# Horizontal scan stage: x2's statistics as two ScalarE passes, its residual add on GpSimd

### What is the reference?

```python
def _gn(v, G=16, eps=1e-5):
    g = v.reshape(B_, G, C_ // G, H_, W_)
    m = jnp.mean(g, axis=(2, 3, 4), keepdims=True)
    s = jnp.var(g, axis=(2, 3, 4), keepdims=True)
    return ((g - m) / jnp.sqrt(s + eps)).reshape(v.shape)

def _L1_conv_ref(inp, weights, conv_w, conv_b):      # inp: (16, 32, 256, 256) f32
    # out[0] = x[0]; out[i] = relu(w[i-1] * out[i-1] + x[i]), in four directions
    ctx = jnp.concatenate([lc, rc, uc, dc], axis=1)
    out = jnp.einsum('bkhw,ck->bchw', ctx, conv_w) + conv_b[None, :, None, None]
    return jnp.maximum(out, 0.0)

x = x + _L0_conv_ref(_gn(x), ...)
x = x + _L1_conv_ref(_gn(x), ...)                    # gives x2
x = x + _L2_conv_ref(_gn(x), ...)                    # needs mean and variance of x2
```

### Which lines change?

VectorE no longer adds x_in to y and no longer runs the batch-norm statistics; its program in this phase is the scans and resets, and a handful of small operations at the end of the phase. A new GpSimd program does the add, 256 times, on the same tiles. ScalarE runs two more passes over y for each chunk, Identity and Square with bias minus the old mean, each with a sum over the row into `sums`; their full-size outputs go as scratch to the PSUM bank that the chunk's mixing has left. Mean and variance are made from the sums at the end. TensorE's next use of that PSUM bank now waits for the second of the two passes, and the loads of x_in wait for GpSimd's add where they waited for the statistics.

```diff
-                        sp.wait_ge(stat, b * NCH + k + 1)
+                        sp.wait_ge(added, b * NCH + k + 1)
                         sp.dma_start(x_in[:, k % 4, :], part(x1, b, k)).then_inc(x_full[k % 4], 16)
...
                 def store(b, k):
-                    act.wait_ge(added, b * NCH + k + 1)
+                    act.wait_ge(added, b * NCH + k + 5)
                     act.dma_start(part(x2, b, k), y[:, k % 2, :]).then_inc(y_out[k % 2], 16)
+
+                def count(b, k):
+                    if k == 0:
+                        act.activation(neg[:, :], norm[:, bass.ds(b, 1), 2], ACT.Copy, scale=-1.0).then_inc(neg_ready, 1)
+                        act.wait_ge(neg_ready, b + 1)
+                    seen = ps[:, k % 4, :, :].rearrange("p k n -> p (k n)")
+                    act.activation(seen, y[:, k % 2, :], ACT.Identity, bias=neg[:, 0:1],
+                                   accum_out=sums[:, bass.ds(b, 1), 0, k]).then_inc(summed, 1)
+                    act.wait_ge(summed, b * NCH + k + 1)
+                    act.activation(seen, y[:, k % 2, :], ACT.Square, bias=neg[:, 0:1],
+                                   accum_out=sums[:, bass.ds(b, 1), 1, k]).then_inc(stat, 1)
...
                             rectify(b - 1, NCH - 2 + k)
+                        if k >= 3:
+                            count(b, k - 3)
+                        elif not first:
+                            count(b - 1, NCH - 3 + k)
...
-                def add(b, k):
-                    m = b * NCH + k
-                    dve.wait_ge(evac, m + 5)
-                    dve.tensor_tensor(y[:, k % 2, :], y[:, k % 2, :], x_in[:, k % 4, :], ALU.add).then_inc(added, 1)
-                    dve.wait_ge(added, m + 1)
-                    if k == 0:
-                        dve.wait_ge(agg_done, 2 * b + 1)
-                    for i in range(2):
-                        last = dve.bn_stats(bns[:, 2 * k + i, :], y[:, k % 2, i * 512:(i + 1) * 512])
-                    last.then_inc(stat, 1)
...
                         scan_chunk(dve, n, xn[:, k % 2, :], [gt[:, d, k * LE:(k + 1) * LE] for d in range(2)],
                                    S[:, k % 2, :, :], M[:, k % 2, :, :], step)
-                        if k >= 2:
-                            add(b, k - 2)
-                        elif not first:
-                            add(b - 1, NCH - 2 + k)
-                            if k == 1:
-                                aggregate(b - 1)
...
+            @block.gpsimd
+            def _(pool):
+                pool.sem_inc(added, 4)
+                with pool.Fori(0, NB) as b:
+                    for k in range(NCH):
+                        pool.wait_ge(evac, b * NCH + k + 5)
+                        pool.tensor_tensor(y[:, k % 2, :], y[:, k % 2, :], x_in[:, k % 4, :], ALU.add).then_inc(added, 1)
...
                         pe.wait_ge(pb_full[k % 2], b * (8 * NCH) + 16 * (k // 2 + 1))
-                        pe.wait_ge(evac, n + 1)
+                        pe.wait_ge(stat, n + 1)
```

More of the change, by code:

```diff
@@ L842, in horizontal_phase @@
         S, M = sb("S", [P, 2, 2, LE]), sb("M", [P, 2, 2, LE])
-        coef = sb("coef", [P, 3])
-        bns = sb("bns", [P, 2 * NCH, 6])
-        agg = sb("agg", [P, 2])
+        coef, neg = sb("coef", [P, 3]), sb("neg", [P, 1])
+        sums, total = sb("sums", [P, NB, 2, NCH]), sb("total", [P, NB, 2])
+        square = sb("square", [P, NB])
         ps = mem.enter_context(nc.psum_tensor("ho_ps", [P, 4, 2, 512], F32))
         sem = lambda n: phase_sem(nc, mem, ("ho_" + n))
-        passed = sem("passed")
         y_out = [sem(f"y_out{i}") for i in range(2)]
@@ L852, in horizontal_phase @@
         x_full, pb_full = [sem(f"x_full{i}") for i in range(4)], [sem(f"pb_full{i}") for i in range(2)]
-        xn_ready, step, mixed, evac, added, stat, agg_done = (sem("xn_ready"), sem("step"), sem("mixed"), sem("evac"), sem("added"), sem("stat"), sem("agg"))
+        xn_ready, step, mixed, evac, added, stat, neg_ready = (sem("xn_ready"), sem("step"), sem("mixed"), sem("evac"), sem("added"), sem("stat"), sem("neg"))
+        closing, summed = sem("closing"), sem("summed")
         part = lambda a, b, k: a[b].rearrange("c (q r) w -> (c q) (r w)", q=Q)[:, k * LE:(k + 1) * LE]
@@ L880, in _ @@
                 act.sem_inc(xn_ready, 1)
+                act.sem_inc(stat, 4)
                 for out in y_out:
@@ L921, in _ @@
                     store(NB - 1, k - 1)
+                    count(NB - 1, k - 1)
                     rectify(NB - 1, k)
                 store(NB - 1, NCH - 1)
+                count(NB - 1, NCH - 1)
                 for out in y_out:
@@ L928, in _ @@
             def _(dve):
-                dve.sem_inc(agg_done, 1)
-                dve.sem_inc(stat, 4)
                 dve.sem_inc(step, 16)
-                def add(b, k):
-                    m = b * NCH + k
-                    dve.wait_ge(evac, m + 5)
-                    dve.tensor_tensor(y[:, k % 2, :], y[:, k % 2, :], x_in[:, k % 4, :], ALU.add).then_inc(added, 1)
-                    dve.wait_ge(added, m + 1)
-                    if k == 0:
-                        dve.wait_ge(agg_done, 2 * b + 1)
-                    for i in range(2):
-                        last = dve.bn_stats(bns[:, 2 * k + i, :], y[:, k % 2, i * 512:(i + 1) * 512])
-                    last.then_inc(stat, 1)
[L945 to L949, removed]
                 def image(b, first):
@@ L969, in _ @@
                     image(b, False)
-                for k in (NCH - 2, NCH - 1):
-                    add(NB - 1, k)
-                aggregate(NB - 1)
+                N = float(QR * W)
+                dve.wait_ge(stat, NB * NCH + 4)
+                ch = Chain(dve, closing)
+                ch.then(dve.tensor_reduce(total[:, :, :], sums[:, :, :, :], AX.X, ALU.add))
+                ch.then(dve.tensor_scalar(total[:, :, :], total[:, :, :], 1.0 / N, None, ALU.mult))
+                ch.then(dve.tensor_tensor(mv[:, :, 0], norm[:, :, 2], total[:, :, 0], ALU.add))
+                ch.then(dve.tensor_tensor(square[:, :], total[:, :, 0], total[:, :, 0], ALU.mult))
+                ch.then(dve.tensor_tensor(mv[:, :, 1], total[:, :, 1], square[:, :], ALU.subtract))
+            @block.gpsimd
[5 more added lines that the diff above has]
+                        pool.tensor_tensor(y[:, k % 2, :], y[:, k % 2, :], x_in[:, k % 4, :], ALU.add).then_inc(added, 1)
             @block.tensor
```

### What did one profiled run look like?

The page is one execution under the profiler, slowest core; times in us unless marked ns, Lnnn a source line. Parts: engine busy times, 40 slices in busy tenths (PEclk is TensorE's granted clock), DMA queues, the critical chain, the costliest instruction groups (busy, mean ns, idle before and its releaser), DMA issues. The chain is left out here.

```text
span 11647.9 us, 229194 instructions
## 1 busy us (share of the span) xinstructions
PE 9051.3 (78%) x94534; PEld 4448.5 (38%) x94534; DVE 8483.7 (73%) x8708; ACT 3344.1 (29%) x2364; POOL 392.1 (3%) x661
## 2 busy tenths in 40 slices
PE   8778858888888688888888887888885777777776
PEld 4543323333333233333333334555452334343343
DVE  7567779999999899999999993222225666666664
ACT  4310024444444221211111111111113444444442
POOL 0001100000000000000000000000000010110011
PEclk9889979999999899999999998889997888888888
DMA  9699978888888544444444446677663777777777
GB/s 323 204 280 349 320 176 222 221 228 227 227 227 227 186 162 132 132 133 132 133 131 134 132 132 155 166 174 173 171 168 100 168 174 174 170 173 167 174 176 166
DMA packets 1665137, 2158.91 MB, mean 185 GB/s; under 512 B 699347, under 2 KB 1305750, under 8 KB 1638934
## 3 DMA queue, kind: packets, MB, share of 16 engines
q1 hardware_dynamic: 1443094, 1600.93, 52.5%
q0 software_dynamic: 77568, 277.40, 7.7%
q10 hardware_dynamic: 143872, 272.68, 7.3%
HBM read 1457.07 MB, written 693.64 MB: 185 GB/s over the span
## 5 line engine op out<-in xcount | busy, mean ns | idle before, releaser
L1174 PE MATMUL dw_ps<-dw_tile,dw_diag 32*32 32x512 f32 x36864 | 1366.6, 648 | 316.8 <-issue 294.5
L699 PE MATMUL ve_ps<-ve_S,held_w_dir 128*128 128x512 f32 x2048 | 1143.5, 642 | 496.8 <-DVE ve_S L685 492.7
L1127 DVE BATCH_NORM_STATS2 dw_bns<-dw_out 128x6 f32<-128x512 f32 x512 | 316.5, 681 | 1317.4 <-ACT dw_out L1195 1317.4
L674 DVE TENSOR_TENSOR_SCAN ho_S<-ho_gate,ho_xn 128x1024 f32<-128x1024 f32 x512 | 1141.5, 2272 | 89.6 <-ACT ho_xn L906 48.4
L674 DVE TENSOR_TENSOR_SCAN ve_S<-ve_gate,ve_xn 128x1024 f32<-128x1024 f32 x512 | 1145.5, 2279 | 72.7 <-DMA ve_gate<-gates 46.0
L1174 PEld LDWEIGHTS dw_ps<-dw_tile,dw_diag 32*32 32x32 f32 x36864 | 861.4, 107 | 821.2 <-issue 615.7
L699 PE MATMUL ho_ps<-ho_S,held_w_dir 128*128 128x512 f32 x2048 | 1149.7, 645 | 0.0
L680 DVE TENSOR_TENSOR_SCAN ho_M<-ho_gate,ho_S 128x1024 f32<-128x1024 f32 x512 | 1145.3, 2279 | 0.7
L680 DVE TENSOR_TENSOR_SCAN ve_M<-ve_gate,ve_S 128x1024 f32<-128x1024 f32 x512 | 1145.3, 2279 | 0.0
L700 PE MATMUL ve_ps<-ve_M,held_w_neg 128*128 128x512 f32 x2048 | 1112.4, 626 | 0.0
L700 PE MATMUL ho_ps<-ho_M,held_w_neg 128*128 128x512 f32 x2048 | 1108.4, 624 | 0.0
(11 more groups left out here) (169 smaller groups left out, 10137.9 us busy)
## 6 DMA issues: line engine op xcount, KB each, us to landing
ve_gate<-gates SPq DMA_DIRECT2D x518, 512.0 KB, 5.9
sp_xin<-x SPq DMA_DIRECT2D x128, 1024.0 KB, 9.2
iv_xin<-x SPq DMA_DIRECT2D x128, 1024.0 KB, 11.9
x<-iv_xin POOLq DMA_DIRECT2D x128, 1024.0 KB, 9.2
ve_img<-x SPq DMA_DIRECT2D x64, 2048.0 KB
pb<-ve_img SPq DMA_DIRECT2D x64, 2048.0 KB
ho_x_in<-x SPq DMA_DIRECT2D x256, 512.0 KB, 4.0
ho_pb_in<-pb SPq DMA_DIRECT2D x256, 512.0 KB
```

The lines of the kernel that those rows point to most:

```text
L674: dve.tensor_tensor_scan(flat(S[:, d, :], r), flat(gate[d], r), flat(xn, r), 0.0, ALU.mult, ALU.add).then_inc(step, 1)
L699: nc.tensor.matmul(out, w_pos[:, first + d, :], S[:, d, e], start=(d == 0 and extra is None), stop=False)
L1127: last = dve.bn_stats(bns[:, s * Q + q, :], out[:, s % 4, q, :])
L1174: last = nc.tensor.matmul(ps[C * j:C * j + C, s, q, :].rearrange("p (r w) -> p r w", w=W), diag[C * q:C * q + C, u, n, :], tile[C * q:C * ...
```

### What were the times without the change?

| | |
|---|---|
| time, median of 3 runs | 11635.5 us (11633.04 to 11642.94) |
| the profiled execution | 11649.67 us, span 11647.9 us |
| TensorE clock granted, mean | 0.89 of full speed |
| busy over the span | PE 78%, VectorE (DVE) 73%, ScalarE (ACT) 29%, GpSimd (POOL) 3% |
| busy in 6000 to 6400 us, inside the horizontal phase | PE 323.86 us, DVE 391.47 us, ACT 79.85 us, POOL 0.00 us; PE clock 0.93 |

### What happened to the run time?

New time over old: 1.0086, so slower.

The changed kernel takes 11734.9 us (median, 11728.55 to 11752.71) against 11637.82 us before: a ratio of 1.0086, 95% interval 1.0068 to 1.0103, about 97 us slower. That is beyond the upper end of the predicted range, 11695 us, and the kernel became slower where a gain was forecast.

A forecast was written before the change was run, and what follows sets the result against it. VectorE was taken to bound the horizontal phase at 11.87 us a chunk; 9.34 us of scans and resets plus 2.3 us for the add in line saved 0.23 us, times 256 is 59 us, giving 11577 us, range 11000 to 11695.

The forecast's parts named there:

- VectorE bounds the phase: Horizontal phase: VectorE sets the pace at 11.87 us a chunk, of which add and statistics take 2.46 us.
- an add that costs VectorE nothing: Horizontal phase: GpSimd's add overlaps freely, 648 us go, about 10990 us; given one chance in five.
- The two ScalarE passes stay off the path: Horizontal phase, ScalarE: with two more passes, four at 1.24 us make 5 us a chunk, off the path.
- Add and scans exclude each other, and the add goes in line: Horizontal phase: GpSimd's add and VectorE's scans exclude each other; the add adds 2.3 us a chunk, from 1.84 to 2.76.
- That a scan waits while the add runs: Horizontal phase: add and scans each read two SBUF tiles, so a VectorE scan waits during GpSimd's add, about 2.3 us.
- TensorE needs 8.84 us a chunk and would follow: Horizontal phase: TensorE at its faster pace needs 8.84 us a chunk, so it follows VectorE at 9.34 us.
- The sum, 9.34 + 2.3 = 11.64 us a chunk: Horizontal phase: VectorE's scans and resets plus GpSimd's add in line, 0.23 us a chunk less than before, 59 us in all.
- The strongest way to slower: Horizontal phase: GpSimd's add takes three streams' 2.76 us in line with the scans, 12.10 us a chunk, about 11695 us.

### Why was the prediction wrong?

The main cause: GpSimd's add holds VectorE's scans and column copies up. This hold is 2.1 us a chunk, which takes back most of the 2.5 us saved. And where the add falls by itself, two holds hit one chunk and none the next, so that TensorE's mixing outlasts every second chunk and VectorE waits for it, 235 us in all. With the add left out the kernel took 11000 us (0.944 of before), with each add made to wait until VectorE begins a new chunk's S scans 11546 us (0.990), as the change had it 11735 us (1.0086). By these ratios the hold costs 4.6% and the place where it falls another 1.8%, and 1.8% is more than the 1.0% that was left.

- VectorE bounds the phase, and its add and statistics are worth about 2.5 us a chunk: right. A chunk took 11.87 us before and 9.43 us with the add left out, and the forecast for an add that costs VectorE nothing, about 10990 us, was met by the 11000 us (one run) of that kernel.
- The two ScalarE passes stay off the path: right. They measured 1.11 and 1.12 us, each followed by 0.19 us to read the sum out. With the add back on VectorE and both passes in place the kernel took 11278.6 us, 3.3% less than before, and VectorE waited 2.1 us in all for the mixing.
- Add and scans exclude each other, and the add goes in line: right, with the size near. 2.3 us was forecast from a range of 1.84 to 2.76, and 2.08 us measured where each add was made to start with the scans. The Trainium skill, "SBUF — State Buffer", section "Who interferes with whom", has VectorE's second input, where both lie in SBUF, come through an interface shared with GpSimd's reads. The trace agrees: a pair of scans with two SBUF inputs takes 6.58 us beside an add, 4.46 us without one.
- That a scan waits while the add runs: right, but not all that waits. The column copies, 4 elements each, were held as well, up to 2251 ns in place of 165 (median). They stand directly in front of TensorE's start on a chunk. The same section counts copies among the instructions that can take the shared interface, in their 2-port modes; the 2251 ns fit that, and no run here shows the mode in which these copies ran.
- TensorE needs 8.84 us a chunk and would follow, so that VectorE never waits for it: this is the step that failed. 8.84 us was read from a chunk at full pace. In the changed kernel TensorE stands idle 5.2 us in every second chunk, then begins at about half its pace (granted clock 0.84 in the 11 us from there, 1.00 in the next 8.4 us), and that chunk's mixing takes 10.4 us. The trace of the kernel before had such chunks too; this one lasts from 6130.27 to 6140.81, 10.5 us:

```profile
6130.27 1.81 PE L696 MATMUL ho_ps<-ho_pb_in,keep_ident 128*128 128x512 f32 x2 [4.49 <-DVE ho_S L685]
...
6139.79 1.02 PE L700 MATMUL ho_ps<-ho_M,held_w_neg 128*128 128x512 f32 x2
```

  There it was hidden under 11.87 us of VectorE. Now it faces a VectorE chunk without a hold, 9.39 us, and the rest is a wait: 1.44 us in the chunk looked at, 235 us in the whole phase, 0.92 us a chunk. The forecast had put this wait at nothing. Without it the 12.26 us a chunk would be 11.34 us, under the 11.64 us forecast.
- The sum, 9.34 + 2.3 = 11.64 us a chunk, treated the hold as spread evenly. Spread evenly by one more wait on GpSimd, a chunk took 11.45 us and the kernel was 1.0% faster. Left to fall where it did, a chunk took 12.26 us: 0.39 us more than before, times 256, is 100 us, and 97 us were measured.
- The strongest way to slower was named as a longer add, 2.76 us in line with the scans. It was the wrong one: the hold, 2.08 us, was shorter than forecast, and the time still came out above the range.

What was not separated: how much of the 1.44 us would go if TensorE began at full pace with the holds as uneven as they are. By the rows, 10.4 us less the two slow pairs' extra (1.86 + 1.52 - 2 x 0.86 = 1.66 us) is 8.7 us, under the 9.39 us of VectorE, so the wait should vanish; this is worked out, not run. And the one more wait on GpSimd did two things at once: it spread the holds evenly, and it freed the copies in front of TensorE's start. That the even spread is what counts is argued from the traces: with it a mixing of 10.5 us still occurred and cost no wait, as VectorE's chunk took 11.45 us. A kernel with the hold in the copies of every chunk was not run.

### What carries over to other kernels?

Work moved from VectorE to GpSimd is not off the path merely because the engine is another: here scans that read two SBUF tiles, and copies that read one, were held while GpSimd's add ran, and 2.1 us of the 2.5 us saved came back in line. The move that paid was the other one, the statistics to ScalarE: with it alone the kernel was 3.3% faster than before. Where two engines alternate on double buffers, compare them chunk by chunk, not by the mean: a hold that fell twice in one chunk and not in the next cost more than one hold in each, as the second engine's slowest chunk (10.4 us) then met the first one's shortest (9.39 us). A delay to a fixed place may be worth more than an early start; here one more wait was worth 1.8%.

### What did the runs show of the hardware that was not expected?

- The recorded span of the GpSimd add was no measure of what it cost VectorE. The same add is recorded with a minimum of 2338 ns and a mean of 3379 ns in the changed kernel, and with a mean of 4023 ns where it was made to start with the scans; it held VectorE up for 2.08 us there. The rows fit a span that begins with a wait for VectorE's instruction under way. In the kernel where adds start with the scans (second S scan and add, start us, duration us):

```profile
6006.92 4.37 DVE L674 TENSOR_TENSOR_SCAN ho_S<-ho_gate,ho_xn 128x1024 f32<-128x1024 f32 x1
6004.80 4.34 POOL L980 TENSOR_TENSOR ho_y<-ho_y,ho_x_in 128x1024 f32<-128x1024 f32 x1 [7.04 <-DVE ho_S L685]
```

  The first S scan, begun at 6004.71 before the add, kept its 2.2 us; the second took 4.37 us, 2.1 us more than without an add, and the add ended at 6009.14, 2.2 us after the second scan's start.
- VectorE's copies of 4 elements a partition were recorded with up to 2251 ns beside a GpSimd add, and with 159 ns on average in the kernel before: the hold, 2.03 us a pair in the timeline, was as long as that of a scan of 1024 elements, 2.12 us.
- TensorE's granted clock in this phase was lower the longer it waited for VectorE in all: 0.90 to 0.91 in the changed kernel (706 us of waits), 0.92 to 0.93 before (618 us), 0.95 with the add started at the S scans (558 us), 1.00 with the add on VectorE (444 us) or left out (192 us). With the add on VectorE it idled 1.4 to 1.6 us between pairs of chunks and stayed at its higher level, 2.4 GHz.
